# A graph layer's edge loop: column numbers and edge weights in PSUM, another order inside a lot

## The edit

The bank that holds the scores gets two more regions: `iota_psum` (128 columns, a copy of `iota_row`, written once) and `wgt_psum` (32 columns, the edge weights of the lot). The one-hots compare against the first; the products multiply by the second, which ScalarE writes with a second exp ahead of the one that still goes to `gathered`. On VectorE the one-hots of lot n+2 come after the products of lot n. On TensorE the transposes of lot n+2 and the scores of lot n+1 stand between the first and the second group of lot n's sums; the registers with block and bank numbers are loaded at the head of the lot. ScalarE takes exp first, then copies the transposed one-hots of lot n+1 (before: n+2), then the finished sums.

```diff
--- before.py
+++ after.py
@@ -707,7 +707,10 @@
         sum_banks = ctx.enter_context(nc.psum_tensor("sum_banks", [P, 2, 512], F32))
         turned = ctx.enter_context(nc.psum_tensor("turned", [P, TILES * P], BF16))
         f_banks = ctx.enter_context(nc.psum_tensor("f_banks", [P, BATCH, 512], F32))
-        scores = ctx.enter_context(nc.psum_tensor("scores", [P, 512], F32))[:, 0:TILES * PIECE]
+        scores_bank = ctx.enter_context(nc.psum_tensor("scores", [P, 512], F32))
+        scores = scores_bank[:, 0:TILES * PIECE]
+        iota_psum = scores_bank[:, TILES * PIECE:TILES * PIECE + P]
+        wgt_psum = scores_bank[:, TILES * PIECE + P:TILES * (PIECE + H) + P].rearrange("p (t h) -> p t h", h=H)
         f0, f1, f2, f3 = (f_banks[:, i, :] for i in range(4))
         t8, ad, blk, lots, bounds = sh["t8"], sh["ad"], sh["blk"], sh["lots"], sh["bounds"]
         iota_row, node_col, ident = sh["iota_row"], sh["node_col"], sh["ident"]
@@ -999,12 +1002,15 @@
                     last = t.transpose(turned[:, tile * P:tile * P + P], halves_of[:, l % 3, tile, :, 1], ident_bf[:, :])
                 last.then_inc(s_tr, 1)
 
-            def by_node(it, l):
+            def blocks_of(n):
+
+                return words_of(mybir.EngineType.PE, blk[0:1, ds(n * GROUPS, GROUPS)], NB - 1)
+
+            def by_node(it, l, blocks):
 
                 n = number(it, l)
                 pe.wait_ge(s_ot, n + 1)
                 wait_freed(pe, s_scored, n)
-                blocks = words_of(mybir.EngineType.PE, blk[0:1, ds(n * GROUPS, GROUPS)], NB - 1)
                 for tile in range(TILES):
                     last = t.matmul(scores[:, tile * PIECE:tile * PIECE + PIECE], onehot_t[:, l % 2, tile, :],
                                     t24[:, ds(blocks[tile // G], 1), :].rearrange("p a w -> p (a w)"),
@@ -1015,13 +1021,14 @@
                 return t.matmul(sum_banks[:, bank, 0:TB].rearrange("p a w -> p (a w)"), zeros[:, 0:P], zeros[:, :],
                                 start=True, stop=False, skip_group_check=True)
 
-            def sums(it, l):
+            def sums(it, l, banks_of, blocks):
                 n = number(it, l)
-                banks_of = words_of(mybir.EngineType.PE, lots[0:1, ds(n, 1), 0:GROUPS + 1]
-                                    .rearrange("a l w -> a (l w)"), 1)
                 pe.wait_ge(s_cp, n + 1)
                 zero(ds(banks_of[GROUPS], 1))
                 for g in range(GROUPS):
+                    if g == 1:
+                        transposes(*after(it, l, 2))
+                        by_node(*after(it, l, 1), blocks)
                     pe.wait_ge(s_mul, n * GROUPS + (g + 1))
                     for k in range(G):
                         last = t.matmul(sum_banks[:, ds(banks_of[g], 1), 0:TB].rearrange("p a w -> p (a w)"),
@@ -1030,10 +1037,12 @@
                 last.then_inc(s_sum, 1)
 
             def lot(it, l, piece):
-                by_node(*after(it, l, 1))
-                transposes(*after(it, l, 2))
+                n = number(it, l)
+                blocks = blocks_of(number(*after(it, l, 1)))
+                banks_of = words_of(mybir.EngineType.PE, lots[0:1, ds(n, 1), 0:GROUPS + 1]
+                                    .rearrange("a l w -> a (l w)"), 1)
                 piece(2 * l)
-                sums(it, l)
+                sums(it, l, banks_of, blocks)
                 piece(2 * l + 1)
 
             def dense(bank, pairs, signal):
@@ -1184,8 +1193,8 @@
             for bank in range(2):
                 zero(slice(bank, bank + 1))
             transposes(0, 0)
-            by_node(0, 0)
             transposes(0, 1)
+            by_node(0, 0, blocks_of(0))
             pe.wait_ge(s_w, 16 * LOADS3)
             pe.wait_ge(s_set, 2)
             all_segments(pe, lot, piece, mix)
@@ -1203,6 +1212,7 @@
 
             def weights(it, l):
                 act.wait_ge(s_d, number(it, l) + 1)
+                s.activation(wgt_psum, e[:, :, :], ACT.Exp)
                 s.activation(gathered[:, l, :, C:TB], e[:, :, :], ACT.Exp).then_inc(s_p, 1)
 
             def block_out(it, l):
@@ -1216,9 +1226,9 @@
                 s.copy(acc[:, ds(place, 1), :], sum_banks[:, ds(bank, 1), 0:TB]).then_inc(s_cp, 1)
 
             def lot(it, l, piece):
+                weights(it, l)
+                turned_out(*after(it, l, 1))
                 block_out(it, l)
-                weights(it, l)
-                turned_out(*after(it, l, 2))
                 piece(2 * l)
                 piece(2 * l + 1)
 
@@ -1329,7 +1339,6 @@
             act.wait_ge(s_ready, 1)
             load_mix(TAIL_BATCH)
             turned_out(0, 0)
-            turned_out(0, 1)
             act.wait_ge(s_w, 16 * LOADS3)
             all_segments(act, lot, piece, mix)
             act.wait_ge(s_out, 16 * ITERS)
@@ -1403,6 +1412,7 @@
             new_chain()
             sweeps(dve, sweep_group, lower_tops)
             new_chain()
+            step(v.tensor_copy(iota_psum, iota_row[:, :]))
             step(v.tensor_copy(ident_bf[:, :], ident[:, :]))
             left = rest[:, :, :].rearrange("p k (b w) -> p k b w", w=H)
             for i in range(3):
@@ -1427,7 +1437,7 @@
                 wait_freed(dve, s_sum, n - 2 if not isinstance(n, int) or n > 2 else 0)
                 dve.wait_ge(s_col[l], 16 * it + 16)
                 within = col[l][:, :, :, :].rearrange("p g k w -> p (g k) w")[:, :, 1:2].bitcast(F32)
-                v.tensor_tensor(onehot[:, l % 3, :, :], iota_row[:, :].unsqueeze(1).broadcast_to([P, TILES, P]),
+                v.tensor_tensor(onehot[:, l % 3, :, :], iota_psum.unsqueeze(1).broadcast_to([P, TILES, P]),
                                 within.broadcast_to([P, TILES, P]), ALU.is_equal).then_inc(s_sel[l], 1)
 
             def weigh(it, l):
@@ -1448,16 +1458,16 @@
 
                 tiles = slice(g * G, g * G + G)
                 value = gathered[:, l, tiles, 0:C].rearrange("p k (a d) -> p k a d", d=HD)
-                v.tensor_tensor(value, value, gathered[:, l, tiles, C:TB].unsqueeze(3).broadcast_to([P, G, H, HD]),
+                v.tensor_tensor(value, value, wgt_psum[:, tiles, :].unsqueeze(3).broadcast_to([P, G, H, HD]),
                                 ALU.mult).then_inc(s_mul, 1)
 
             def lot(it, l, piece):
                 weigh(it, l)
-                select(*after(it, l, 2))
                 piece(2 * l)
                 dve.wait_ge(s_p, number(it, l) + 1)
                 for g in range(GROUPS):
                     product(it, l, g)
+                select(*after(it, l, 2))
                 piece(2 * l + 1)
 
             ff_done = [0]
```

## What the kernel has to compute

```python
Wh = (h @ W.T + b).reshape(N, HEADS, HEAD_DIM)                 # 4 heads of 64
e = leaky_relu(alpha_src[idx_i] + alpha_dst[idx_j], 0.2)
ex = exp(e - m[idx_i])
denom = segment_sum(ex, idx_i)
out = segment_sum((ex / denom[idx_i])[:, :, None] * Wh[idx_j], idx_i)
```

## The kernel as it stood

| | |
|---|---|
| median time | 3115.51 us |
| span of the profiled execution | 3117.0 us |
| busy: TensorE, weight loads, VectorE, ScalarE, GpSimd | 2181.7, 1529.3, 1882.2, 792.2, 2160.0 us |
| one gather on GpSimd, min / median / max | 942 / 946 / 1994 ns |
| first and last start of a gather | 571.6 and 3044.3 us |
| from 1500 to 1700 us: GpSimd busy | 153.68 us in 153 instructions |
| gathers waiting for finished sums | 9.5 us, 22 times |
| VectorE, two sources of which one in PSUM, 128x512 fp32 (L1600) | two in 1.42 us |
| granted TensorE clock, mean | 0.847 |

### One profiled run, no edit

The page is one execution under the profiler, slowest core; times in us unless marked ns, Lnnn a source line. Parts: engine busy times, 40 slices in busy tenths (PEclk is TensorE's granted clock), DMA queues, the critical chain, the costliest instruction groups (busy, mean ns, idle before and its releaser), DMA issues.

```text
span 3117.0 us, 40701 instructions
## 1 busy us (share of the span) xinstructions
PE 2181.7 (70%) x10817; PEld 1529.3 (49%) x10818; DVE 1882.2 (60%) x3946; ACT 792.2 (25%) x1396; POOL 2160.0 (69%) x2141
## 2 busy tenths in 40 slices
PE   1001984177778787787977879778778787787877
PEld 0000552155555555555655556555555555555554
DVE  8998552265664656666566664656655656666463
ACT  6000442022222222222222222222222222222222
POOL 1008777677777777777777777777777777777770
PEclk6555997588989988989889898889989988989988
DMA  6000221434344444444444444444444444444462
GB/s 188 0 0 13 75 74 41 96 101 119 96 103 124 102 111 116 104 123 103 115 110 104 122 102 124 102 103 123 102 106 124 102 117 108 105 123 103 123 91 29
DMA packets 271584, 306.05 MB, mean 98 GB/s; under 512 B 164258, under 2 KB 210856, under 8 KB 271080
## 3 DMA queue, kind: packets, MB, share of 16 engines
q0 software_dynamic: 97760, 251.60, 30.9%
q1 hardware_dynamic: 140098, 18.08, 3.9%
q10 hardware_dynamic: 33480, 33.36, 3.4%
HBM read 276.25 MB, written 26.62 MB: 97 GB/s over the span
## 4 chain that ended last, share of the span: by engine, by line
PE 50%; DVE 14%; issue 8%; POOL 6%; ACT 2%; DMA 1%; ACTq 0%; DVEq 0%; POOLq 0%; SPq 0%; another core or an unknown queue 0%
PE sum_banks L1027 26%; PE f_banks L1042 9%; POOL gathered L965 6%; DVE onehot L1430 5%; PE turned L999 3%; PE f_banks L1161 2%; DVE gathered L1451 2%; PE f_banks L1086 1%; PE sum_banks L1015 1%; PE f_banks L1067 1%; PE f_banks L1162 1%; DVE he L1579 1%; DVE he L1582 1%; PE f_banks L1068 1%; ACT onehot_t L1202 1%
## 5 line engine op out<-in xcount | busy, mean ns | idle before, releaser
L965 POOL DMA_INDIRECT gathered<-table,col x1872 | 1898.4, 1014 | 572.9 <-issue 563.2
L1027 PE MATMUL sum_banks<-gathered,onehot 128*128 128x260 f32 x3744 | 1070.5, 449 | 105.7 <-DVE gathered L1451 104.4
L1027 PEld LDWEIGHTS sum_banks<-gathered,onehot 128*128 128x128 f32 x3744 | 824.8, 226 | 298.1 <-issue 133.0
L1451 DVE TENSOR_TENSOR gathered<-gathered 128x512 f32<-128x512 f32 x936 | 591.4, 692 | 50.6 <-ACT gathered L1206 47.8
L1430 DVE TENSOR_TENSOR onehot<-iota_row,col 128x1024 f32<-128x1024 f32 x236 | 288.9, 1225 | 448.4 <-PE sum_banks L1027 448.0
L290 POOL DMA_INDIRECT edge_list<-payload,pos x244 | 249.9, 1024 | 293.4 <-DVE pos L411 216.5
L1202 ACT COPY onehot_t<-turned 128x1024 bf16<-128x1024 bf16 x236 | 238.6, 1011 | 332.5 <-PE turned L999 330.2
L1216 ACT COPY acc<-sum_banks x234 | 87.8, 375 | 915.4 <-PE sum_banks L1027 700.0
L999 PE MATMUL turned<-ident_bf,onehot 128*128 128x128 bf16 x1888 | 157.7, 231 | 165.6 <-DVE onehot L1430 165.5
L999 PEld LDWEIGHTS turned<-ident_bf,onehot 128*128 128x128 bf16 x1888 | 115.3, 103 | 183.7 <-DVE onehot L1430 145.6
L1009 PE MATMUL scores<-t,onehot_t 128*128 x1880 | 100.1, 175 | 122.0 <-DVE scored L1439 82.0
(11 more groups left out here) (322 smaller groups left out, 2564.0 us busy)
## 6 DMA issues: line engine op xcount, KB each, us to landing
gathered<-table,col POOLq DMA_INDIRECT x1872
xn_batch<-xn ACTq DMA_DIRECT2D x13, 512.0 KB, 4.3
x_all<-in_x SPq DMA_DIRECT2D x1, 6144.0 KB
x_batch<-in_x ACTq DMA_DIRECT2D x12, 512.0 KB
out<-xf ACTq DMA_DIRECT2D x12, 512.0 KB
edge_list<-xn_all SPq DMA_DIRECT2D x2, 2176.0 KB, 14.1
edge_list<-payload,pos POOLq DMA_INDIRECT x244
col<-edge_list SPq DMA_DIRECT2D x236, 8.0 KB, 2.1
```

Of the source, the lines that this page charges most:

```text
L965: g.indirect_dma_start(gathered[:, l, t, :], None, sh["table"], bass.IndirectOffsetOnAxis(ap=col[l][:, t // G, t % G, 0:1], axis=0)).then_ ...
L1027: last = t.matmul(sum_banks[:, ds(banks_of[g], 1), 0:TB].rearrange("p a w -> p (a w)"), onehot[:, l % 3, g * G + k, :], gathered[:, l, g * ...
L1451: v.tensor_tensor(value, value, gathered[:, l, tiles, C:TB].unsqueeze(3).broadcast_to([P, G, H, HD]), ALU.mult).then_inc(s_mul, 1)
```

## On the chip

Change in run time: +2.2%.

The changed kernel takes 3184.82 us (median of four, 3172.76 to 3194.96) against 3115.6 us: a ratio of 1.0218, 95% interval 1.0191 to 1.0246. It is slower, by about 2%.

What follows compares the result with a forecast made beforehand. The prediction took GpSimd's chain of gathers to bound the edge stage. From 3115 us it took 105 us won on gathers and added 15 us given back in dense iterations: 3025 us, range 2980 to 3090.

Steps and rivals of the forecast that it cites:

- A vector instruction with two SBUF operands does hold back a gather: On VectorE and GpSimd: a two-source SBUF instruction holds a gather's start until it ends, 1.99 us against 0.94 us.
- 105 us was forecast: On GpSimd: time to win from gathers, some four fifths of their excess of about 135 us over 0.94 us each.
- the two groups kept their durations: On VectorE: one-hots (289 us) and products (591 us) keep their own durations with one large operand out of SBUF.
- GpSimd's chain of gathers bounds the edge stage: On GpSimd: eight gathers a lot, about 9.95 us, fill 2461 us almost without a break; TensorE and VectorE have slack.
- I count the order as a gain of under 1 us a lot: On TensorE, VectorE and ScalarE: the new order gains under 1 us a lot, needed so consumers follow at 10.0 us.
- The prediction's other side: In TensorE's sums: waiting for one-hots costs 0.5 us more a lot in iterations with pieces, ring fills; about 3150 us; slower 0.13.
- The 15 us "given back": In the dense iterations: consumers will not follow at 10.0 us a lot in every one, priced at 15 us lost.
- The second exp was priced at some 58 us: On ScalarE: the second exp adds about 0.25 us a lot, some 58 us where VectorE waits for it.

## Review

### Why the prediction was wrong

Three of its steps held. A vector instruction with two SBUF operands does hold back a gather that starts inside it; the change took 96 us from the gathers where 105 us was forecast; and the two groups kept their durations (682 and 1218 ns, 692 and 1225 before). The Trainium skill, page "SBUF — State Buffer", section "Who interferes with whom", says that a VectorE instruction with two SBUF inputs contends with a GpSimd instruction that reads SBUF. The traces agree: 1.52 us for a gather begun inside such an instruction, 0.94 us for one begun inside a one-hot with an operand in PSUM.

**The step "GpSimd's chain of gathers bounds the edge stage" failed.** It was read from GpSimd's row alone: busy or issuing all the time, 9.5 us of waits. The chain of work that ended last, followed back through the kernel before, has 50% of the span on TensorE and 6% on GpSimd. In a run that kept the old order, left out the second exp and moved the two operands to a PSUM bank of their own (freed by laying both sum banks in one, so that the sums of neighbouring blocks overlap), the gathers lost 108 us, and the kernel 24 us (3089.2 against 3112.8); GpSimd's waits for sums rose to 110.0 us. The ring of six lots had hidden a second limit. In a batch of 191.8 us the twelve dense lots (with pieces of the feed-forward networks or of the mixer between their steps) take 147.9 us, 12.3 us each, and there the exchange between TensorE, VectorE and ScalarE sets the pace; the six plain lots take 43.9 us. GpSimd runs ahead in the dense ones, is caught up in the plain ones, and is hardly seen to wait (9.5 us). Made faster, it meets the full ring. The gathers did bind where two plain iterations follow each other late in the loop: the second of them fell from 55.5 to 44.9 us.

**The step "I count the order as a gain of under 1 us a lot" had the wrong sign, and the order is the cause of the loss.** With the new order alone and all operands in SBUF the kernel took 3186.5 us, 74 us more than before on that chip and as much as with the whole change (3184.8). It adds 6 us to a batch: 7.3 us in the dense iterations, less 0.9 us in the plain one. The one-hots come after the products, TensorE needs them after the first quarter of the sums, and the other three quarters, with all that TensorE does next, stand behind them; before, the sums ran right behind the products. VectorE's share of the chain that ended last went from 14 to 26%. With the one-hots back ahead of the products, in the otherwise new order, it was 12% and the kernel took 3152.1 us. So the late one-hots are shown to cost 34 of the 74 us. The other 39 lie in the place of the scores inside the sums, in ScalarE's copying the sums last (TensorE's zeroing waits 206.9 us for that copy in this run, and never did before), or in both; no run divides them. Changing ScalarE's order alone took the kernel to 3291.0 us, by another wait, for the copy of the transposed one-hots.

TensorE's clock fell with the new order. From 900 to 3000 us the mean granted clock was 0.85 of 2.4 GHz instead of 0.89, and TensorE was busy for 81.5 us more with the same matmuls, with 5.3 us less idle time. In one stretch the clock fell to 1.2 GHz while TensorE stood still for 4.93 us, and four matmuls then took 2.10 instead of 1.14 us. The Trainium skill, page "TensorE: Matmul & The Clock Gate", section "What's actually happening", has the clock set by how busy the engine has been; the fall inside that pause fits it. With the one-hots early again the clock recovered only from 0.86 to 0.87. How much of the loss would remain at an unchanged clock no run separates.

The prediction's other side had the right mechanism, a longer wait inside the sums and a full ring, with 3150 us; it was given 0.13, and was 35 us too low. It counted 0.5 us a lot, in the iterations with pieces alone; these became longer by 0.6 us a lot, and those with the mixer by 0.8 us. The 15 us "given back" because the consumers do not follow were a fifth of the 84 us that went that way in the old order (108 less 24). The second exp was priced at some 58 us where VectorE waits for it, but the sum of 3025 us has no such term; beside the new order, VectorE's wait for the weights grew by 18 us (89.1 to 106.9), and what it costs the kernel was not measured by itself.

Two parts of the change hang together. The two regions are in the bank that TensorE writes the scores to, so the scores may not be written while VectorE reads the others; the new order sees to that. The Trainium skill, page "PSUM — Partial Sum Buffer", section "PSUM bank collisions raise a hardware error", says that two engines on one bank and the same partitions at once are an error, not a wait; no run here shows it. So an order that keeps the engines apart is the price of that placement. This one cost about 70 us for an effect that, with a bank free, was worth 24 us (without the second exp); whether a cheaper one would do was not tried.

### What to carry to other kernels

An engine that is always busy is not thereby the only limit: look at its share of the chain that ended last, and where a ring evens out dense and light stretches, cut the time by stretch, and ask in each how fast the others could go. Moving a wait into the middle of a chain of matmuls puts all that follows behind it; price that, and not the wait alone. Compare busy time at equal instruction counts, but read the granted clock beside it, as the busy time can move without it. Before an operand goes to a PSUM bank that another engine writes, price the order that keeps the two apart.

### What the runs showed of the hardware

A gather that starts while VectorE runs an instruction with both operands in SBUF can be held until it ends, up to 1.04 us on 0.95; with one operand in PSUM it is not held, and the vector instruction is not slower for it (1218 against 1225 ns for the one-hots). Counted over the whole traces, 145 of 215 gathers begun inside a one-hot took over 1 us before, and 79 of 373 begun inside a product; after the change none of 191 and none of 438 took over 0.96 us. With both groups moved to a bank of their own the mean gather was 956 ns at a median of 946 ns; nearly all of what is left comes from gathers begun inside vector instructions that still read SBUF twice.

Busy time of TensorE moved by 118 us between kernels with the same 10817 matmuls: 2167.8 us with the one-hots early in the new order, at a mean granted clock of 0.833, and 2285.8 us with ScalarE's order changed alone, at 0.827. The kernel before had 2181.7 us at 0.847, so the clock alone does not order them.
